# First layer's key parts and key stacks on ScalarE's DMA queue, the query's on the sync engine's, in a four-layer attention kernel with its order planned anew

## The chip, the cores and the metric

The kernel runs on all 8 cores of one Trainium2 chip. The time is that of the device in microseconds, for the slowest core. A profile is of one execution, and shows one core in full: the slowest.

## The reference, cut to what matters

The input is 2 batches of 1024 tokens of 128 features. A layer norm is followed by a transformer of 4 layers with 16 heads of 8 features, causal, with a relative position term and a 512-wide feed-forward part; beside it stands a small linear layer. Then come an attention with 16 heads of 64 features and a mixture of 8 experts (top 2) with a shared one.

```python
for l in range(4):
    xn = _ln(h, ln1_w[l], ln1_b[l])
    h = h + _attn(xn, ...)            # q.k + (q+u).r, shifted, masked, softmax, v, Wo
    fn = _ln(h, ln2_w[l], ln2_b[l])
    h = h + gelu(fn @ W1[l].T + b1[l]) @ W2[l].T + b2[l]
```

## The kernel before, in words

Four cores take one batch, and each computes the four layers for all 1024 tokens of it; only the last attention and the experts are divided among the cores. A layer is cut into 4 chunks `c` of 256 tokens; `k = 4 * layer + c` counts them from 0 to 15. Of each chunk a unit `u` is one group of 4 heads, 4 units to a chunk. Chunk `c` attends to the keys of chunks 0 to `c`, so the first layer's chunk 0 can work as soon as its own queries and keys are there.

**How a chunk gets its operands.** `N1` normalises (VectorE), `L1` transposes (TensorE) and scales (ScalarE), `Q` and `KV` project. Query, rotated query and key are each split into three bf16 parts that add up to the f32 value: `S1` and `S2` are ScalarE's conversions, `S1R` and `S2R` take the rests (VectorE for k below 2, GpSimd from k = 2). The parts then have to be spread from one layout over the partitions to another, and this goes through DRAM. `SW(k, a)` writes part `a`: one DMA of 128 KB for the two query tensors and one of 64 KB for the key. `SR(k, a)` waits until part `a` has landed in DRAM, and reads group `a` back in: into `qst` 2, 4 and 6 blocks of 8 rows for a = 0, 1, 2, and into `kst` 1, 2 and 3 blocks. A row is 4096 bf16, 8 KB, so the queries take 768 KB and the keys 384 KB a chunk, 1152 KB in 6 DMAs, after 576 KB written in 6. All 12 are issued by the sync engine (SP), which does nothing but wait and issue, strictly in the planned order.

**What runs on them.** `A(u, i)` makes scores without the last two rows, and VectorE takes each row's maximum (`mxa`, `mxb`). `MS` splits the maximum on GpSimd, `M` transposes it, `M2` copies it to `nm` (VectorE) and SP sends it into the last two rows of `qst`. `B(u, st)` makes the scores again with the maximum inside, ScalarE takes the exponential into `prob`, `PV` multiplies with the values. `A` runs up to 6 units ahead of `B`. The first `A` of a chunk waits for all 6 stack reads (`stack_in{c}`), and in layers 0 and 1 for the position rows (`POSR`), which in layer 0 are loaded by ScalarE's queue in 4 DMAs a chunk, and in layer 1 by SP's.

**What sets the order.** A planner, `make_plan`, lists the steps with their engines, guessed durations and dependencies, and `in_order` puts them one after another: it always takes the step whose possible start, less a bonus from the tables HEAD_START, BY_CHUNK, BY_K, CHUNK0 (k = 0), LAYER0 (k = 1 to 3) and LAYER3 (k from 12), is the smallest; in ties URGENCY decides. Every engine then issues its instructions in this one order, and waits on semaphores. In the planner's picture DMA issues of SP take an engine named DGE. `G0(c)` transposes the input of chunk c, `NB1(k)` adds a bias row to it on GpSimd after `G0`.

Of the kernel before, what the change touches and what calls it, by code (L numbers as in the profile page):

```python
# [25 lines left out]
NB, S, D = 2, 1024, 128  # L26
# [102 lines left out]
STACK_IN = 5.0  # L129
ROW_IN = 1.843  # L130
HOLD = 0.16
ENDED = 0.053
AHEAD_A = 6


# [86 lines left out]
def make_plan():  # L222
# [10 lines left out]
    def before(k, first, u):  # L233
# [191 lines left out]
def build(nc, x_d, wall_d, vc_d, vb_d, wt_d, fb_d, ld_d, da_d, lu_d, ua_d, rot_d, pos_d,  # L425
# [1372 lines left out]
```

## Time and profile before

| | |
|---|---|
| time, median of 3 runs | 840.87 us (840.68 to 842.46) |
| the profiled execution's own time | 841.39 us |
| its span on the slowest core | 839.6 us (the eight cores: 834.0 to 839.6) |
| outside of the span | 1.8 us |
| TensorE busy | 769.7 us, 92% of the span |
| VectorE, ScalarE, GpSimd busy | 579.0, 484.9, 150.1 us |
| DMA of the sync engine's queue | 41.67 MB, 18.1% of the 16 DMA engines' span |
| DMA of ScalarE's queue | 3.74 MB, 1.7% |

Matmuls are pipelined, and their ends are modelled, so a busy TensorE may still work at a low clock: the granted clock is a column of its own. The DMA share is that of the core's 16 DMA engines.

### The profile page before, as it was taken

Reading aid. Unit: us, or ns where it says so; the run is one execution under the profiler, and the core shown is the slowest. Engines: PE = TensorE matmul, PEld = TensorE weight load, DVE = VectorE, ACT = ScalarE, POOL = GpSimd, SP = SyncE. Lnnn points to the kernel's source line nnn. Section 1 sums busy time; section 2 is a strip of 40 time slices with the busy share of each in tenths; the row PEclk is TensorE's granted clock in tenths of the full one; section 3 lists DMA queues with packets and bytes.
Section 4 is the critical chain, followed back from the end, with each engine's and each line's share of the span. In section 5 each row is a group of like instructions: output and inputs, shape, how many; then the busy total and the mean of one; then the engine's idle time right before and its main releaser. Section 6 shows DMA issues by size and latency. Waiting matters only on the chain.

```text
span 839.6 us, 17721 instructions; the slowest of 8 cores (834.0 to 839.6 us)
## 1 busy us (share of the span) xinstructions
PE 769.7 (92%) x7226; PEld 506.0 (60%) x7226; DVE 579.0 (69%) x1401; ACT 484.9 (58%) x696; POOL 150.1 (18%) x297
## 2 busy tenths in 40 slices
PE   2679989999998999999998999999999999898998
PEld 2445655666665566666565556666566566554687
DVE  4679688676777788776787786577878623356744
ACT  2114656576556756566565656776665764467642
POOL 4230330211313231211223201212211001000000
PEclk8659999999999999999999999999999999999999
DMA  3951441020132412030121320140300111000011
GB/s 107 211 160 41 133 116 30 20 68 2 40 99 58 114 34 55 10 79 2 51 72 27 101 58 3 44 144 2 86 1 2 27 59 45 15 1 1 2 55 40
DMA packets 34512, 46.53 MB, mean 55 GB/s; under 512 B 5850, under 2 KB 30320, under 8 KB 31472
## 3 DMA queue, kind: packets, MB, share of 16 engines
q1 hardware_dynamic: 32416, 41.67, 18.1%
q10 hardware_dynamic: 2016, 3.74, 1.7%
q8 instruction: 57, 0.93, 0.5%
q14 instruction: 23, 0.19, 0.1%
HBM read 35.56 MB, written 9.57 MB: 54 GB/s over the span
## 4 chain that ended last, share of the span: by engine, by line
PE 75%; DVE 14%; ACT 5%; issue 3%; POOL 2%; DMA 0%; DVEq 0%; POOLq 0%; ACTq 0%
PE ctxb L1173 15%; PE scores L1144 12%; PE bank L1110 11%; PE bank L1215 4%; PE scores L1205 3%; DVE mxb L1504 3%; DVE mxa L1504 3%; PE scores L1150 3%; PE bank L1356 3%; PE bank L1119 3%; ACT prob L942 2%; PE bank L1079 2%; PE scores L1331 2%; PE bank L1251 2%; PE bank L1341 2%
## 5 line engine op out<-in xcount | busy, mean ns | idle before, releaser
L942 ACT ACTIVATE prob<-scores 128x1024 f32<-128x1024 f32 x320 | 286.9, 937 | 185.2 <-PE scores L1144 104.3
L1504 DVE TENSOR_REDUCE mxa<-bank 128x1 f32<-128x512 f32 (+3 forms) x352 | 207.2, 633 | 49.4 <-PE bank L1119 48.5
L1110 PE MATMUL bank<-kst,qst 96*128 96x512 bf16 (+1 forms) x640 | 190.3, 348 | 8.0 <-DMA kst<-scr 2.3
L1144 PE MATMUL scores<-qst,kst 98*128 98x256 bf16 (+1 forms) x1280 | 187.1, 263 | 2.1 <-ACT prob L942 1.1
L1504 DVE TENSOR_REDUCE mxb<-bank 128x1 f32<-128x512 f32 x256 | 164.3, 681 | 34.0 <-PE bank L1110 33.4
L1173 PE MATMUL ctxb<-prob,vst 128*18 128x256 f32 (+1 forms) x2560 | 152.4, 361 | 0.0
L1144 PEld LDWEIGHTS scores<-qst,kst 98*128 98x128 bf16 x1280 | 118.4, 98 | 41.5 <-ACT prob L942 5.9
L1110 PEld LDWEIGHTS bank<-kst,qst 96*128 96x128 bf16 x640 | 59.8, 99 | 68.6 <-issue 25.3
L1173 PEld LDWEIGHTS ctxb<-prob,vst 128*18 128x18 f32 x2560 | 60.1, 97 | 67.1 <-issue 31.1
L1119 PE MATMUL bank<-identb,bmask 128*128 128x128 bf16 (+2 forms) x352 | 88.9, 252 | 0.0
L1150 PE MATMUL scores<-bmask,identb 128*128 128x256 bf16 x256 | 67.3, 275 | 0.0
L823 POOL TENSOR_SCALAR vare<-mv 128x2 f32<-128x2 f32 x40 | 10.1, 253 | 241.9 <-DVE mv L1421 241.6
L849 POOL TENSOR_SCALAR mxs<-mxa 128x8 bf16<-128x8 f32 x64 | 15.2, 237 | 177.3 <-DVE mxa L1511 102.3
L1114 PE MATMUL bank<-kst,qst 96*128 96x128 bf16 x256 | 41.9, 226 | 1.0 <-DVE vst L1493 0.3
L1048 PE MATMUL bank<-ident,xn 128*128 128x128 f32 x72 | 15.9, 304 | 28.5 <-DVE xn L1427 27.3
L1119 PEld LDWEIGHTS bank<-identb,bmask 128*128 128x128 bf16 x352 | 35.6, 101 | 4.7
L1432 DVE TENSOR_TENSOR h<-bank,h 128x256 f32<-128x256 f32 x32 | 13.5, 422 | 30.0 <-PE bank L1215 23.6
L1205 PE MATMUL scores<-x2t,wall 128*128 128x256 f32 x128 | 31.6, 390 | 1.9 <-ACT x2t L876 1.8
L1215 PE MATMUL bank<-wall,hid 128*128 128x128 f32 x256 | 31.9, 278 | 1.5 <-DVE mxa L1504 0.6
L1215 PEld LDWEIGHTS bank<-wall,hid 128*128 128x128 f32 x256 | 29.9, 192 | 3.2 <-issue 1.6
L834 POOL TENSOR_TENSOR h<-h,vb 128x256 f32<-128x256 f32 x32 | 23.8, 743 | 44.1 <-DVE xn L1427 30.1
L1048 PEld LDWEIGHTS bank<-ident,xn 128*128 128x128 f32 x72 | 7.8, 146 | 38.2 <-DVE xn L1427 26.1
(195 smaller groups left out, 1041.4 us busy)
## 6 DMA issues: line engine op xcount, KB each, us to landing
scr<-parts SPq DMA_DIRECT2D x48, 128.0 KB, 1.9
qst<-scr SPq DMA_DIRECT2D x16, 384.0 KB
qst<-scr SPq DMA_DIRECT2D x16, 256.0 KB
wall<-in_moe SPq DMA_DIRECT2D x14, 224.0 KB, 2.5
scr<-parts SPq DMA_DIRECT2D x48, 64.0 KB, 2.3
kst<-scr SPq DMA_DIRECT2D x16, 192.0 KB
qst<-scr SPq DMA_DIRECT2D x16, 128.0 KB
kst<-scr SPq DMA_DIRECT2D x16, 128.0 KB
```

The costliest lines, as they stand in the source:

```text
L834: pool.tensor_tensor(h[:, span(k), :], h[:, span(k), :], row, ALU.add).then_inc(s("bias_added"), 1)
L942: act.activation(prob[:, e % PBUF, :, 0:w], scores[n % 2][:, :, 0:w], ACT.Exp, scale=SCALE0).then_inc(s("scores_free"), 1)
L1110: mm = pe.matmul(out[:, 0:whole].rearrange("p (j t) -> p j t", t=CW), queries, kst[0:KDOT, l % 2, k0 // CW:(k0 + whole) // CW, head, :], s ...
L1114: mm = pe.matmul(out[:, whole:w], queries, kst[0:KDOT, l % 2, (k0 + whole) // CW, head, 0:w - whole], start=first_here, stop=not diagonal)
L1119: mm = pe.matmul(b[:, 0:n * w].rearrange("p (y t) -> p y t", y=n)[:, :, w - P:], bmask[:, :], identb[:, :].unsqueeze(1).to_broadcast([P, n ...
L1144: mm = pe.matmul(scores[n % 2][:, r, 0:w], kst[0:KMAX, l % 2, st // TPC, g * GH + r, st % TPC * P:(st % TPC + 1) * P], qst[0:KMAX, c, g * ...
L1150: mm = pe.matmul(scores[n % 2][:, r - 1:r + 1, 0:P], identb[:, :], bmask[:, :].unsqueeze(1).to_broadcast([P, 2, P]), start=False, stop=True)
L1173: mm = pe.matmul(ctxb[32 * r:32 * r + 2 * SLOT, CW - w:CW], both, prob[:, n % PBUF, r, 0:w], start=(st == 0 and not g % 2), stop=(st == ke ...
L1205: mm = pe.matmul(scores[n % 2][:, m, :], wall[:, k // NC % 2, W1 + m * P:W1 + (m + 1) * P], x2t[:, k % 2, :], start=True, stop=True)
L1215: mm = pe.matmul(b[:, x * P:(x + 1) * P], hid[:, m, x * P:(x + 1) * P], wall[:, k // NC % 2, W2 + m * P:W2 + (m + 1) * P], start=(m == 0), ...
L1356: mm = pe.matmul(b[y * HD1:(y + 1) * HD1, 0:P], v1[:, t, head * HD1:(head + 1) * HD1], pt[i][:, t * P:(t + 1) * P], start=(t == 0), stop=( ...
L1504: ins = dve.tensor_reduce(out, bank_of(step)[:, 0:n * w].rearrange("p (h t) -> p h t", h=n), AX_X, ALU.max)
```

## The change

In layer 0 (k = 0 to 3) the key's half of `SW` and `SR` leaves the sync engine. Two new steps, `SWK` and `SRK`, are issued by ScalarE: 3 writes of the key's parts and 3 reads of the key's stack a chunk, 24 DMAs in all. `SR` and `SRK` both wait for both queues' writes of their part. The bytes are the same. Nothing changes for k from 4 on in what is issued by whom. The tables of the planner have new numbers throughout, so the order of all steps on all engines may differ.

```diff
         for a, made in enumerate(("S1", "S2", "S2R")):
             step(("SW", k, a), u, [("DGE", .8)], [(made, k)] + ([("SW", k, a - 1)] if a else []))
-            step(("SR", k, a), u, [("DGE", .75)], [(("SW", k, a), 3.0)] + ([("SR", k, a - 1)] if a else []))
+            if k < NC:
+                step(("SWK", k, a), u, [("ACT", .5)], [(made, k)] + ([("SWK", k, a - 1)] if a else []))
+                step(("SRK", k, a), u, [("ACT", .6)],
+                     [(("SW", k, a), 3.0), (("SWK", k, a), 3.0)] + ([("SRK", k, a - 1)] if a else []))
+            step(("SR", k, a), u, [("DGE", .75)],
+                 [(("SW", k, a), 3.0)] + ([(("SWK", k, a), 3.0)] if k < NC else []) + ([("SR", k, a - 1)] if a else []))
...
                 deps += [(("SR", k, len(GROUPS) - 1), STACK_IN)]
+                deps += [(("SRK", k, len(GROUPS) - 1), STACK_IN)] if k < NC else []
...
                     load(scr[k, 2 - a:4 + a:1 + 2 * a].rearrange("n p t -> p n t"), parts[:, buf, 0:2, a],
                          f"part{a}_out{buf}")
-                    load(scr[k, 6 + a], parts[:, buf, 2, a], f"part{a}_out{buf}")
+                    if k >= NC:
+                        load(scr[k, 6 + a], parts[:, buf, 2, a], f"part{a}_out{buf}")
...
-                    load(kst[row:row + 2 * keys * HD0 - 1:2, l % 2, c].rearrange("p h t -> p (h t)"),
-                         rows_of[6 * HD0:(6 + keys) * HD0], f"stack_in{c}")
+                    if k >= NC:
+                        load(kst[row:row + 2 * keys * HD0 - 1:2, l % 2, c].rearrange("p h t -> p (h t)"),
+                             rows_of[6 * HD0:(6 + keys) * HD0], f"stack_in{c}")
...
+                if kind == "SWK":
+                    _, k, a = step
+                    if a == 0:
+                        if fresh(act, "part1", SPLIT1[("S1", k)] + 1):
+                            act.wait_ge(s("part1"), SPLIT1[("S1", k)] + 1)
...
+                    load(scr[k, 6 + a], parts[:, k % 2, 2, a], f"part{a}_out{k % 2}")
+                if kind == "SRK":
+                    _, k, a = step
+                    if fresh(act, f"part{a}_out{k % 2}", 32 * (k // 2 + 1)):
+                        act.wait_ge(s(f"part{a}_out{k % 2}"), 32 * (k // 2 + 1))
...
+                    load(kst[row:row + 2 * keys * HD0 - 1:2, k // NC % 2, k].rearrange("p h t -> p (h t)"),
+                         rows_of[6 * HD0:(6 + keys) * HD0], f"stack_in{k}")
```

Of the tables only a few entries are told here. The bonus of a step is the sum of its entries for its k; it is in the planner's microseconds, and a larger one has the step taken earlier.

```
                                     before                              after
L1, k = 2   (HEAD+BY_CHUNK+BY_K+LAYER0)  1.02 + 0.23 - 0.12 + 5.70 = 6.83    1.13 + 0.05 - 0.12 + 1.64 = 2.70
SW, k = 2   (the same)                   0.41 - 1.17 - 0.51 + 1.91 = 0.64    0.21 - 2.31 - 0.51 + 0.11 = -2.50
NB1, k = 2  (the same)                   1.65 - 1.70 + 0.10 + 2.95 = 3.00    1.60 - 1.86 + 0.10 + 1.66 = 1.50
MS, unit 0  (with CHUNK0 for LAYER0)     0.06 + 0.00 + 0.00 + 0.23 = 0.29    0.09 + 0.00 + 0.00 + 0.50 = 0.59
```

ENDED, a delay after the last TensorE part of a bank's use, goes from 0.053 to 0.033, and FIRST, a bonus of the first steps, from 0.01 to 0.471.

## Rows read from the trace of the kernel before

**Rows 1.** Busy time, granted clock (PEclk), DMA share and GB/s by stretch, core 2.

```profile
0.00:20.00 20.00, 5.25 (x18) 3.66 (x18) 9.86 (x36) 4.54 (x8) 9.92 (x25) 0.91 0.39 107
20.00:40.00 20.00, 11.77 (x52) 8.43 (x52) 12.46 (x33) 3.39 (x5) 4.24 (x6) 0.58 0.88 210
40.00:60.00 20.00, 14.35 (x73) 6.97 (x71) 15.46 (x39) 1.27 (x3) 7.38 (x17) 0.59 0.65 170
...
100.00:120.00 20.00, 17.72 (x164) 10.85 (x162) 17.73 (x43) 12.27 (x16) 7.79 (x10) 0.97 0.52 147
...
700.00:840.00 140.00, 126.65 (x985) 92.70 (x983) 72.19 (x206) 72.08 (x157) 0.93 (x2) 0.98 0.08 24
sum 840.00, PE 769.68 PEld 505.99 DVE 578.96 ACT 484.91 POOL 150.09; mean PE 54.98 PEld 36.14 DVE 41.35 ACT 34.64 POOL 10.72
```

**Rows 2.** Waits of TensorE over the whole span: total, times, longest.

```profile
PE bank L1048 <- DVE xn L1427: 27.3, 14, 9.2
...
PE bank L1110 <- DMA kst<-scr: 2.3, 1, 2.3
```

**Rows 3.** The chain of work that ended last, 44 to 58 us: start, length, what.

```profile
44.33 9.41 issue
53.78 0.72 POOL h L834
...
55.76 2.65 DMA qst<-nm
```

**Rows 4.** Timeline of TensorE: start, length, instruction, idle before and its releaser.

```profile
31.65 0.69 PE L1048 MATMUL bank<-ident,xn 128*128 128x128 f32 x2 [7.52 <-DVE xn L1427]
...
44.92 0.39 PE L1110 MATMUL bank<-kst,qst 96*128 96x256 bf16 x1 [2.31 <-DMA kst<-scr]
...
53.01 0.69 PE L1048 MATMUL bank<-ident,h 128*128 128x128 f32 x2
...
58.45 0.61 PE L1144 MATMUL scores<-qst,kst 98*128 98x256 bf16 x2 [0.58 <-DMA qst<-nm]
```

**Rows 5.** Timeline of VectorE, the maxima of chunks 0 and 1.

```profile
38.98 4.86 DVE L1504 TENSOR_REDUCE mxa<-bank 128x2 f32<-128x512 f32 x8
45.56 8.59 DVE L1504 TENSOR_REDUCE mxa<-bank 128x1 f32<-128x384 f32 x16 [1.72 <-PE bank L1119]
```

**Rows 6.** Timeline of SP's DMA issues, chunks 0, 1 and 3.

```profile
25.48 0.75 SPq L694 DMA_DIRECT2D kst<-scr  x1
...
26.82 4.17 SPq L694 DMA_DIRECT2D scr<-parts  x6
33.51 0.53 SPq L694 DMA_DIRECT2D qst<-scr  x1
...
37.37 0.74 SPq L694 DMA_DIRECT2D kst<-scr  x1
...
111.51 0.76 SPq L694 DMA_DIRECT2D kst<-scr  x1
```

**Rows 7.** Issues of parts and stacks, 16 to 66 us: ns minimum, median, maximum; time to landing.

```profile
L694 SPq DMA_DIRECT2D scr<-parts x18: 359/464/573, 16.2 to 44.8; - x18
...
L694 SPq DMA_DIRECT2D kst<-scr x9: 592/737/924, 21.4 to 53.7; - x9
...
DMA to landing us min/median/max: 2.1/4.7/8.8
```

**Rows 8.** DMA busy tenths in 40 slices of the stretch from 34 to 60 us.

```profile
DMA  8895599689998769899985941100098968930007
```

**Rows 9.** Timeline of ScalarE around chunk 3's stack, with its idle time.

```profile
104.81 1.94 ACT L942 ACTIVATE prob<-scores 128x1024 f32<-128x1024 f32 x2 [2.45 <-PE scores L1144]
...
112.55 1.94 ACT L942 ACTIVATE prob<-scores 128x1024 f32<-128x1024 f32 x2 [2.34 <-PE scores L1144]
...
124.53 1.02 ACT L942 ACTIVATE prob<-scores 128x1024 f32<-128x1024 f32 x1 [4.80 <-PE scores L1150]
```

More of the change, by code:

```diff
@@ new lines @@
+CHUNK0 = {'IN': -16.82, 'FIRST': 18.81, 'ROT': 18.63, 'POSR': -3.63, 'DENSE': 1.52, 'LOAD': 30.37, 'SX': 18.65, 'AX': 1.21, 'G0': 0.73, 'N1': 3.61, 'NB1': 9.18, 'L1': 20.74, 'Q': -2.01, 'KV': 19.81, 'S1T': 15.3, 'S1': -0.63, 'S1R': 20.64, 'S2': 9.89, 'S2R': -0.28, 'SW': 9.4, 'SWK': -1.16, 'SRK': 0.33, 'SR': -0.02, 'A': 0.18, 'MS': 0.5, 'M': 0.35, 'M2': -0.35, 'B': -0.15, 'E': 4.78, 'T': 0.55, 'X': 10.64, 'O': 0.08, 'N2': 15.21, 'NB2': -3.08, 'L2': -0.74, 'F1': 0.61, 'F2': 0.78, 'W': -23.54, 'NR': 0.22, 'RT': 14.15, 'LW': -0.43, 'G1': 0.6, 'RAW': -22.72, 'L2W': -8.78, 'KP': 1.93, 'VP': -1.01, 'OWT': 5.94, 'GATE': -9.78, 'QP': 2.88, 'OWR': -9.15, 'S': 4.26, 'EX': -0.62, 'TP': 0.08, 'CV': 0.33, 'XA': 0.36, 'XT': 0.44, 'ROUTE': 0.98, 'WT': -12.03, 'Y': -1.13, 'UP': -1.02, 'DN': 0.26, 'ML': 15.53}
@@ new lines @@
+LAYER0 = {'IN': 7.95, 'FIRST': -11.58, 'ROT': -3.38, 'POSR': 8.55, 'DENSE': 5.67, 'LOAD': 6.03, 'SX': -0.79, 'AX': 0.1, 'G0': 0.04, 'N1': -0.29, 'NB1': 1.66, 'L1': 1.64, 'Q': 0.42, 'KV': 0.09, 'S1T': 1.27, 'S1': 2.53, 'S1R': -1.85, 'S2': -0.25, 'S2R': 10.74, 'SW': 0.11, 'SWK': -0.01, 'SRK': -0.08, 'SR': -2.53, 'MS': 0.02, 'M2': -0.07, 'PV': -0.03, 'E': -0.26, 'T': -0.09, 'X': 6.0, 'O': -0.02, 'N2': -0.07, 'NB2': 8.41, 'F1': -0.6, 'F2': 0.47, 'W': 10.25, 'NR': 8.68, 'RT': -2.97, 'LW': 0.07, 'G1': 0.18, 'RAW': 14.13, 'L2W': -21.58, 'KP': -0.36, 'VP': 0.13, 'OWT': -0.98, 'GATE': -5.5, 'QP': 4.53, 'OWR': -10.6, 'S': 0.12, 'EX': -1.24, 'CV': 0.01, 'XA': -0.07, 'XT': -0.18, 'ROUTE': 0.31, 'WT': 16.57, 'Y': -7.57, 'UP': 0.18, 'DN': 0.6, 'ML': -1.57}
@@ new lines @@
+LAYER3 = {'IN': 17.44, 'FIRST': -9.15, 'ROT': 3.57, 'POSR': -1.0, 'DENSE': -3.95, 'LOAD': -14.61, 'SX': 11.49, 'AX': 3.82, 'G0': -9.16, 'N1': -0.29, 'NB1': -3.67, 'L1': 0.5, 'Q': 0.05, 'KV': 0.08, 'S1T': -3.98, 'S1': 0.69, 'S1R': -1.66, 'S2': 0.11, 'S2R': 3.57, 'SW': 1.64, 'SWK': -2.14, 'SRK': 9.24, 'SR': -0.12, 'MS': 16.69, 'M': 0.13, 'M2': -0.01, 'PV': -0.01, 'E': 14.13, 'T': -0.19, 'X': 0.11, 'N2': 0.29, 'NB2': 5.29, 'L2': -0.31, 'F1': -0.16, 'F2': 1.24, 'W': 9.27, 'NR': -4.61, 'RT': 8.81, 'LW': 3.4, 'G1': -2.97, 'RAW': -13.44, 'L2W': -4.32, 'KP': 2.87, 'VP': -1.15, 'OWT': -9.56, 'GATE': 7.18, 'QP': 14.93, 'OWR': -0.48, 'S': 10.07, 'EX': 2.8, 'TP': 5.95, 'CV': -5.3, 'XA': -6.11, 'XT': -4.14, 'ROUTE': 3.61, 'WT': -4.28, 'Y': -1.19, 'UP': 0.19, 'DN': -7.3, 'ML': -10.51}
@@ L131 @@
 HOLD = 0.16
-ENDED = 0.053
+ENDED = 0.033
 AHEAD_A = 6
@@ L897, in _ @@
                     load(rot[:, :, cols(c)], rot_d[:, :, cols(c)], f"rot_in{c}")
+                if kind == "SWK":
[3 more added lines that the diff above has]
+                            act.wait_ge(s("part1"), SPLIT1[("S1", k)] + 1)
+                    if a == 1:
+                        if fresh(act, "part2", SPLIT2[("S2", k)] + 1):
+                            act.wait_ge(s("part2"), SPLIT2[("S2", k)] + 1)
+                    if a == 2:
+                        if fresh(act, f"part3_{k % 2}", k // 2 + 1):
+                            act.wait_ge(s(f"part3_{k % 2}"), k // 2 + 1)
+                    load(scr[k, 6 + a], parts[:, k % 2, 2, a], f"part{a}_out{k % 2}")
[3 more added lines that the diff above has]
+                        act.wait_ge(s(f"part{a}_out{k % 2}"), 32 * (k // 2 + 1))
+                    rows_of = scr[k].rearrange("n (d h) t -> (n d) (h t)", d=HD0)
+                    _, _, keys, row = GROUPS[a]
+                    load(kst[row:row + 2 * keys * HD0 - 1:2, k // NC % 2, k].rearrange("p h t -> p (h t)"),
+                         rows_of[6 * HD0:(6 + keys) * HD0], f"stack_in{k}")
                 if kind == "POSR" and not step[1]:
```

13 lines of the change are left out of this document (5 added, 8 removed).

## The prediction

> **What bounds the kernel now.** I read the busy time by stretch first. TensorE is busy 769.68 of 840 us [rows 1], so it idles 70.3 us. In the first 60 us it is busy 5.25 + 11.77 + 14.35 = 31.4 us, so 28.6 us of the idle time lie there, and the granted clock is 0.58 and 0.59 from 20 to 60 us: the idle time also has TensorE work near the lower of its two levels (0.5 of full speed, 1.2 GHz of 2.4). The other 780 us hold only 70.3 - 28.6 = 41.7 us of idle TensorE, 13.35 of them after 700 us. So the kernel is bound by TensorE from about 60 us on, and by the production of the first operands before that. Whatever moves the first `B` earlier moves the end with it; whatever only moves a transfer after 60 us does not.
>
> I read the waits of TensorE next, to see who holds it [rows 2]. The largest is for normalised tiles (27.3 us), most of it in the start. Only one 2.3 us wait is for a key stack. The timelines give its place: TensorE stands until 44.92 for chunk 1's stack [rows 4]. VectorE, which takes the maxima, stood idle 1.72 us for the same cause: chunk 0's maxima end at 38.98 + 4.86 = 43.84, chunk 1's begin at 45.56 and last until 54.15 [rows 5]. Then comes the path of the row maxima (GpSimd, TensorE, VectorE, a DMA of 2.65 us) [rows 3], and `B` begins at 58.45 [rows 4].
>
> The chain of waits also shows what the order does there. For 9.41 us GpSimd waits, then adds the bias row of chunk 2 at 53.78 (`NB1(2)`), and only then begins with `MS` [rows 3]. `NB1(2)` waited for `G0(2)`, which TensorE reaches at 53.01, behind all the `A` of chunk 1 [rows 4]. The maxima of chunk 0 had been ready since 43.84. So up to 10 us before `B`'s real start its first four units had their maxima, and the order kept them back.
>
> **The change, part 1: fewer issues on the path of chunk 1's stack.** The sync engine begins chunk 1's six stack reads at 33.51 and ends at 37.37 + 0.74 = 38.11, that is 4.60 us [rows 6]. Three key reads of 0.737 leave it [rows 7]: 3 x 0.737 = 2.2 us. The wait for the written part that stands before them ends one write sooner, 0.46 us [rows 7]. So the last read can be issued about 2.7 us sooner. But the last read was issued by 38.11 and landed at 44.92, 6.8 us later, and the DMA engines are busy eight or nine tenths in most slices of 34 to 45 us [rows 8] and 0.88 of 20 to 40 us [rows 1]. The 1152 KB of a chunk's stack alone take 1.152 MB / 0.210 MB/us = 5.5 us at the rate of that stretch. There the transfers are the bound rather than the issue. The gain in landing is thus between 0 (bytes alone) and 2.7 us (issue alone), and what the end sees of it is capped at VectorE's idle time, 1.72 us.
>
> The new tables move two things in the same stretch. `L1(2)` loses 4.1 of its bonus. In the trace it stands ahead of the first `A`, and holds TensorE 7.52 us until 31.65 [rows 4], while chunk 0's stack had been asked for by 25.48 + 0.75 = 26.23 [rows 6]. If the stack landed by the median 4.7 us [rows 7], it was there at 30.9, so `A` can begin 0.7 us sooner, and up to 31.65 - 26.23 - 2.1 = 3.3 us sooner by the shortest landing. And `SW(2)` loses 3.1, so chunk 2's writes would compete later with chunk 1's reads. Either lifts the cap: 1.72 + 0.7 = 2.4, at most 1.72 + 3.3 = 5.0. I take 1.3 us for part 1, about half of the way from nothing to the lifted cap of 2.4, since the engines are nearly full; bounds 0 and 2.7.
>
> The Trainium skill, DMA: Bandwidth & Descriptors, section "Issuing engines are not separate DMA queues", says that DMAs from different issuing engines share the same 16 engines, and that using several issuers saves only the issuing time. The busy slices agree with it as far as they go. By it alone the landing moves by nothing where the transfers are the bound, and the sum below loses its 1.3; by issue times alone it would be 2.7.
>
> **Part 2: the order before the first `B`.** `NB1(2)` loses 1.5 of bonus and `MS` of unit 0 gains 0.3, so they approach each other by 1.8. If `MS` of chunk 0 comes before it, `B` can begin from 43.84 + (58.45 - 54.15 = 4.30) = 48.1. It is then limited by what else is to be done: 8.59 us of maxima, at which TensorE works too. What could be filled is at most the gap from the end of the maxima to `B`, 4.30 us. But the planner takes a step by its possible start, VectorE's for `MS`, and TensorE's for `A`, which in its picture is nearly always sooner; this holds until `A` is six units ahead, and it stays so. And a key stack asked for on another engine has the planner believe chunk 1's `A` can begin sooner, which speaks against an early `MS`. So I take 0.7 of 4.30; bounds 0 and 4.3.
>
> **Part 3: what ScalarE pays.** It gets 24 issues: 12 x 0.464 + 12 x 0.737 = 14.4 us [rows 7], 3.6 us a chunk. For chunks 0 to 2 ScalarE's emptiness hides it (busy 3.39 + 1.27 = 4.7 of the 40 us from 20 to 60 [rows 1]); without that cover the 10.8 us would delay `S1` and `S2` and the stacks with them. Chunk 3 is another matter. Its reads are issued up to 111.51 + 0.76 = 112.27 [rows 6], when ScalarE has the exponentials to do. It is busy 12.27 of 100 to 120 us, VectorE and TensorE 17.7 each [rows 1]. Its own idle pieces there are 2.45, 2.34 and 4.80 us [rows 9], which would hide the 3.6 us. The new waits are worse than the issues: `SRK` has ScalarE itself wait until a part has landed in DRAM, 4.7 us in the median after its issue [rows 7], and the exponentials stand behind it, and `PV` and the next `B` on TensorE behind those. The plan keeps 3.0 us between them. The last wait would be 4.7 - 3.0 = 1.7 us, inside an idle piece of 2.3 or more if it falls there. I take a loss of 0.3; bounds 0 and three landings of 4.7 less idle pieces of 9.6, 4.5 us.
>
> **Part 4: chunks 2 and 3 on the sync engine.** It is freed of 3.6 us a chunk. TensorE has no wait for their stacks [rows 2], so I cost it at nothing, hidden by `A` running ahead; without the cover it would be a gain of up to 2.7 us a chunk.
>
> **Part 5: the order of everything else.** Neither rows nor diff show what the new tables do with 41.7 us of idle TensorE after 60 us. The repeated part of it that an order can touch is the wait for normalised tiles: of its 27.3 us, 7.52 stand in rows 4 and 9.24 is the very first, which nothing precedes (9.2 as the longest [rows 2]), so 27.3 - 16.7 = 10.6 us are in other places. The new order can win a good part of it or lose as much again. I take a gain of 2.0, a fifth of it; bounds a gain of 6 and a loss of 5, about half of 10.6 to either side.
>
> **The sum.** 1.3 + 0.7 - 0.3 + 0 + 2.0 = 3.7 us. Against the profiled execution's own 841.39 (span 839.6 and 1.8 around it) that is 837.7. The median of the runs is 0.5 below that execution, so 837.2 us.
>
> **The rivals.**
> Absorbed: the transfers take the same time whoever issues them, and the order brings as much as it loses. For it: rows 8. Against it: the 4.60 us train of issues, and the order kept back at 53.78. Time: 840.9, chance 0.17. The Trainium skill's rule named above would have this part of it true, the first.
>
> The order opens the start: `MS` of chunk 0 comes before `NB1(2)`. Then part 2 gives its 4.3 instead of 0.7, and `A` begins sooner. For it: 10 us in which ready maxima lie still. Against: the planner's rule of choice. Time: 837.2 - 3.6 = 833.6, chance 0.19.
>
> ScalarE held by a landing: `SRK` of chunk 3 comes too early in ScalarE's order. Each of its three waits is then up to 4.7 us with exponentials behind it, 14.1 in all, less the idle pieces 2.45 + 2.34 + 4.80 = 9.6: 4.5 us, and with no gain from part 5 and 2.0 from parts 1 and 2, 840.9 + 4.5 - 2.0 = 843.4. It decides from waits that sum to more than the 9.6 of idle time. For it: ScalarE never waited for a DMA before. Against: only one chunk of the sixteen falls in a busy ScalarE. With a worse order of the later layers it would be more. Chance 0.22.
>
> The forecast, 834.8 to 839.2, has 0.42.
>
> **How the numbers follow.** The bounds of the parts are gains of 2.7, 4.3, 0, 0, 6 and losses of 0, 0, 4.5, 0, 5; all at once is unlikely either way. The range reaches to the start-opened case below (833.6, with 1.6 more for part 5) and a little past the held ScalarE above (843.4): 832.0 to 844.0; 0.08 lie below it and 0.10 above. The likeliest case's own range is 834.8 to 839.2. A measurement of this kernel can tell about 0.2%, 1.7 us, from no change. Faster by more: all of the forecast, the open start, and a little of the others, 0.64. Within 0.2%: most of the absorbed case, 0.15. Slower: 0.21.
>
> **What the profile after would show.** Part 1: `kst<-scr` on ScalarE's queue for k below 4, and the first `A` of chunk 1 at 43.6 or so instead of 44.92; at 44.9 again, the absorbed rival holds. Part 2: the first `B` at about 56.5; near 52 to 54, the start was opened. Part 3: no idle time of ScalarE ended by a DMA from 90 to 125 us, or a short one; over 2 us with TensorE idle in step is the third rival. Part 5: idle TensorE after 60 us near 39.7 instead of 41.7. The prediction would be wrong if the order of the later layers changed by more than 6 us either way, which no row here can exclude.

## The result and the profile after

The changed kernel takes 852.36 us in the median, the kernel before 841.15 us beside it: a ratio of 1.0115 [1.0099, 1.0131], 9.7 us slower. 837.2 had been forecast, with 844.0 as the upper end. In two of the five runs of the changed kernel one die worked at a lower clock (882.77 and 932.85 us); such runs are left out of every ratio here, while they still count in the medians, so the ratio gives 9.7 us where the two medians differ by 11.2.

Where the time went shows first in the busy time by stretch (core 5, the slowest, span 850.5 us; columns as in [rows 1]: TensorE, its weight loads, VectorE, ScalarE, GpSimd, then granted clock, DMA share, GB/s).

```profile
20.00:40.00 20.00, 11.32 (x51) 7.94 (x52) 12.61 (x31) 3.15 (x6) 5.15 (x6) 1.00 0.69 182
40.00:60.00 20.00, 12.99 (x67) 7.17 (x64) 14.87 (x35) 1.69 (x2) 6.66 (x16) 0.69 0.67 166
60.00:80.00 20.00, 16.38 (x136) 10.71 (x137) 13.29 (x32) 7.35 (x11) 3.98 (x10) 0.80 0.32 87
80.00:100.00 20.00, 16.96 (x147) 10.75 (x146) 13.93 (x32) 10.74 (x14) 5.32 (x7) 0.91 0.22 61
100.00:120.00 20.00, 19.35 (x195) 12.44 (x193) 15.08 (x37) 11.20 (x16) 2.81 (x6) 1.00 0.56 141
120.00:160.00 40.00, 34.97 (x325) 22.07 (x324) 27.87 (x67) 22.95 (x30) 9.50 (x16) 0.96 0.22 56
...
200.00:700.00 500.00, 479.68 (x4880) 307.68 (x4879) 361.76 (x850) 324.04 (x418) 98.91 (x194) 1.00 0.17 49
```

Before, TensorE was busy 14.35 us from 40 to 60 and 17.72 from 100 to 120 [rows 1]; the two stretches between had 19.61 and 18.77, and 120 to 160 had 38.84. So TensorE now idles more in four of the five stretches from 40 to 160 us, and the clock is lower from 60 to 100 us (before 0.90 and 1.00). In the 500 us from 200 on it is busy 478.56 before and 479.68 after: nothing is lost there. From 165 us to the end TensorE idles 34.5 us before and 34.3 after, in the mean of the eight cores. The new idle time lies ahead of 165 us. Idle TensorE after 60 us, which the forecast put at 39.7, is 46.5 us up to 850 us on this core.

The timeline of TensorE (start, length, instruction, idle before and its releaser) at the four places of [rows 4]:

```profile
33.13 0.69 PE L1078 MATMUL bank<-ident,xn 128*128 128x128 f32 x2 [7.53 <-DVE xn L1457]
...
44.74 0.61 PE L1144 MATMUL bank<-kst,qst 96*128 96x128 bf16 x4 [4.27 <-DVE turned L1513]
...
49.72 0.37 PE L1140 MATMUL bank<-kst,qst 96*128 96x256 bf16 x1 [0.95 <-issue]
...
62.37 0.61 PE L1174 MATMUL scores<-qst,kst 98*128 98x256 bf16 x2 [2.00 <-DMA qst<-nm]
```

`L1(2)` is 1.5 us later than before, chunk 1's `A` 4.8 us (49.72 against 44.92) and the first `B` 3.9 us (62.37 against 58.45), on the slowest core of each. A new wait of 4.27 us stands in the middle. VectorE's timeline, to set against [rows 5], names its cause on this core:

```profile
43.42 0.48 DVE L1510 TENSOR_SCALAR w<-bank,vc 128x256 f32<-128x256 f32 x1 [3.60 <-DMA rot<-in_rot]
...
50.34 8.59 DVE L1534 TENSOR_REDUCE mxa<-bank 128x1 f32<-128x384 f32 x16 [0.66 <-PE bank L1149]
```

VectorE waits for the rotation table of chunk 2 (`rot`), and chunk 1's maxima begin at 50.34, not at 45.56 [rows 5]. This wait stands on four of the eight cores only (1.25, 1.34, 3.03 and 3.60 us). On all eight a second one stands right ahead of chunk 1's `A`, 0.95 to 5.21 us and 2.8 in the mean, where before had 0 to 2.3 and 1.2. It is longest where nobody waited for `rot` (core 7), and the profile names no releaser for it there:

```profile
48.75 0.37 PE L1140 MATMUL bank<-kst,qst 96*128 96x256 bf16 x1 [5.21 <-issue]
```

What `A` needs at that place are chunk 1's stacks and its position rows. ScalarE's timeline on core 5 shows who kept the table and the position rows back (ACT are its computations, ACTq its DMA issues):

```profile
33.86 0.57 ACT L884 ACTIVATE xt<-bank,vc 128x256 f32<-128x256 f32 x1 [4.16 <-PE bank L1078]
34.29 0.33 ACTq L893 DMA_DIRECT2D scr<-parts  x1
...
35.34 0.56 ACTq L893 DMA_DIRECT2D scr<-parts  x1
35.94 0.88 ACTq L893 DMA_DIRECT2D rot<-in_rot  x1
37.65 2.32 ACTq L893 DMA_DIRECT2D kst<-scr  x2
40.00 5.55 ACTq L893 DMA_DIRECT2D kst<-in_pos  x8
49.78 0.84 ACT L956 ACTIVATE parts<-w 128x768 bf16<-128x768 f32 x1 [15.08 <-DVE vst L1523]
```

Chunk 1's second and third key part, ready at 29.7 and 31.6 us, stand in ScalarE's order behind `L1(2)`, which waited 4.16 us for TensorE, and go out at 34.29 and 35.34. The load of `rot` for chunk 2 stands behind them, at 35.94; before, it went out at 19.74. The position rows of chunk 1 stand behind all of these, at 40.00; before, they went out at 32.38. Chunk 2's first conversion (`S1`) runs at 49.78 instead of 39.15. And the sync engine reads chunk 2's last part very late, at 72.08 instead of 53.03:

```profile
34.28 5.42 SPq L700 DMA_DIRECT2D qst<-scr  x3
...
72.08 0.53 SPq L700 DMA_DIRECT2D qst<-scr  x1
```

One part of the path got shorter. `NB1(2)`, behind which `MS` stood in before [rows 3], is now done at 34.33, at the first `A` (34.13), and `MS` no longer waits for it. GpSimd's timeline:

```profile
34.33 0.72 POOL L842 TENSOR_TENSOR h<-h,vb 128x256 f32<-128x256 f32 x1 [1.89 <-PE bank L1078]
...
55.06 0.25 POOL L857 TENSOR_SCALAR mxs<-mxa 128x8 bf16<-128x8 f32 x1
```

`MS` begins 3.9 us ahead of the end of chunk 1's maxima (50.34 + 8.59 = 58.93); before, it began behind it. Over the eight cores the end of chunk 1's maxima is 3.7 us later than before (57.2 against 53.5), and from there to the first `B` it takes 2.4 us instead of 3.8. The first `B` is late because chunk 1 is late, not because of the path behind the maxima.

One account over all eight cores of each profiled run is used below. It has, as means: the start of the first `B`; TensorE's idle time from there to 165 us; and an estimate of what the lower clock took in that stretch, as busy time times (1 - granted clock), summed over eleven equal pieces.

| kernel | first `B` | idle to 165 | clock to 165 | span |
|---|---|---|---|---|
| before | 57.3 | 6.7 | 2.7 | 836.7 |
| after | 59.6 (+2.3) | 10.3 (+3.6) | 4.7 (+2.0) | 846.4 (+9.7) |

Of the 9.7 us, 7.9 are in these three; 1.8 stay unassigned. Such a remainder of 1 to 3 us is in every run below, so the account ranks causes rather than closing a sum.

### The profile page after: what moved, and what is told of

Read it like the earlier page. It is cut to its first block, busy times and chain, and to the rows that moved or that the text cites. A ratio compares the mean times of both kernels' runs of the same rounds, so it can differ in the third digit from the quotient of the medians.

```text
span 850.5 us, 17720 instructions; the slowest of 8 cores (843.1 to 850.5 us)
## 1 busy us (share of the span) xinstructions
PE 773.4 (91%) x7226; PEld 507.0 (60%) x7226; DVE 578.2 (68%) x1401; ACT 487.9 (57%) x696; POOL 150.1 (18%) x297
## 4 chain that ended last, share of the span: by engine, by line
PE 63%; DVE 12%; ACT 5%; issue 1%; POOL 0%; DVEq 0%
PE ctxb L1203 12%; PE scores L1174 11%; PE bank L1140 9%; DVE mxb L1534 4%; PE bank L1245 3%; PE scores L1235 3%; PE bank L1386 3%; PE bank L1149 2%; PE scores L1180 2%; DVE mxa L1534 2%; PE scores L1361 2%; PE bank L1292 2%; PE bank L1371 2%; PE bank L1281 2%; ACT prob L972 2%
## 5 line engine op out<-in xcount | busy, mean ns | idle before, releaser
L1140 PE MATMUL bank<-kst,qst 96*128 96x512 bf16 (+1 forms) x640 | 192.6, 347 | 8.8 <-issue 2.7
L842 POOL TENSOR_TENSOR h<-h,vb 128x256 f32<-128x256 f32 x32 | 23.7, 742 | 61.1 <-DVE xn L1457 57.2
L956 ACT ACTIVATE parts<-w 128x768 bf16<-128x768 f32 x16 | 13.5, 846 | 35.0 <-DVE vst L1523 21.7
```

The source lines that it names most:

```text
L842: pool.tensor_tensor(h[:, span(k), :], h[:, span(k), :], row, ALU.add).then_inc(s("bias_added"), 1)
L1140: mm = pe.matmul(out[:, 0:whole].rearrange("p (j t) -> p j t", t=CW), queries, kst[0:KDOT, l % 2, k0 // CW:(k0 + whole) // CW, head, :], s ...
```

## The experiments

No kernel here leaves out any of the computation. Each is before or after with steps moved in the list that the planner returns, or with the key's DMAs given to one engine or the other; `put(x, y)` takes step x out and sets it right behind step y. Ratios are to before on the same chip; 0.001 is 0.84 us.

### Queue and order apart

**e1_queue_only.** Before's order, with the key's steps right behind the query's.

```diff
+for _k in range(NC):
+    for _a in range(len(GROUPS)):
+        PLAN.insert(PLAN.index(("SW", _k, _a)) + 1, ("SWK", _k, _a))
+        PLAN.insert(PLAN.index(("SR", _k, _a)) + 1, ("SRK", _k, _a))
```

> The order of before, untouched, with the queue part of the change alone: each key write follows its query write, each key read its query read, on ScalarE's queue (k = 0 to 3). Theory (the loss of 11 us is the new order's: it puts the rotation load of chunk 2 behind key reads on ScalarE, and is worse from the first B to 165 us): 838 to 843 us, since here the rotation load stands behind only the reads of chunk 0. Rival (ScalarE's waits for landings and the second queue cost by themselves): 846 us or more, with idle time of ScalarE or VectorE ended by a DMA.

845.77 us, 1.0052 [1.0032, 1.0071]: the queues alone cost 4.4 us. Two rows of TensorE's timeline and one of the chain of waits (core 2):

```profile
45.25 0.28 PE L1141 MATMUL bank<-kst,qst 96*128 96x256 bf16 x1 [2.32 <-DMA kst<-scr]
...
61.16 0.61 PE L1175 MATMUL scores<-qst,kst 98*128 98x256 bf16 x2 [3.15 <-DMA qst<-nm]
```

```profile
55.89 5.22 DMA qst<-nm
```

Chunk 1's stack is no earlier: 45.25 against 44.92 [rows 4]. Three rows of core 2, SP's and ScalarE's, show why this doesn't tell whether the transfers or the issues were the limit:

```profile
32.27 2.88 SPq L701 DMA_DIRECT2D qst<-scr  x3
...
39.47 0.84 ACT L957 ACTIVATE parts<-w 128x768 bf16<-128x768 f32 x1 [6.21 <-DVE vst L1524]
39.50 0.76 ACTq L894 DMA_DIRECT2D kst<-scr  x1
```

The sync engine is through with chunk 1's reads at 35.15 instead of 38.11. But the last key read stands in ScalarE's order behind chunk 2's first conversion, which waits for VectorE until 39.47, so it is issued 2.1 us later than before (37.37 [rows 6]), and on every core within 0.03 us of that conversion. The stack was asked for later, not sooner.

The row maxima were sent at 55.89, practically as before (55.76 [rows 3]), but took 5.22 us instead of 2.65. ScalarE's position rows of chunk 3, issued at 42.44 before, now go out from 49.70, behind its new waits and reads. The busy time by stretch of e1 (core 2) has their transfers around the maxima:

```profile
50.00:53.00 3.00, 3.00 (x14) 1.35 (x14) 3.00 (x8) 0.00 (x0) 0.00 (x0) 0.50 0.93 207
53.00:56.00 3.00, 1.30 (x6) 0.50 (x4) 1.49 (x4) 0.38 (x1) 1.78 (x6) 0.50 1.00 161
56.00:59.00 3.00, 1.24 (x5) 0.42 (x4) 1.75 (x10) 0.00 (x0) 2.34 (x9) 0.50 0.58 148
```

Before, the DMA share of these three was 0.07, 0.93 and 0.35. e8 below moves these rows ahead, and TensorE's wait for the maxima falls from 1.3 to 0.2 us in the mean of the cores.

**e2_order_only.** After's order, every DMA on the sync engine.

```diff
+PLAN = [_s for _s in PLAN if _s[0] not in ("SWK", "SRK")]
```

> The order of after without the key's steps; the sync engine issues key writes and reads as in before. Theory: the start loses less, as the rotation load of chunk 2 no longer stands behind waits for landings, but the 7.0 us between the first B and 165 us stay: 846 to 849 us. Rival (the queue is the cost): 840 to 842 us.

853.61 us, 1.0146 [1.0130, 1.0162]: the order alone costs 12.3 us. Its first `B` is at 60.2 in the mean, later still than after's 59.6, though no key stands on ScalarE and no core waits for `rot`. TensorE waits 1.1 to 3.8 us for `kst<-scr` ahead of chunk 1's `A` on all eight cores, and on four of them another 3.5 to 4.0 us ahead of chunk 0's. So the late start is the order's as well, and not only the queues'. The same edit of the queues that costs 4.4 us in before's order gives about 2.6 back in after's (1.0146 to 1.0115, intervals that just touch). Its price isn't its own; it depends on what stands around it.

### Which stretch of the order

Splices: the steps of one plan up to a point, then those of the other in its order.

```diff
+PLAN = START + [_s for _s in PLAN if _s not in START]
```

**e3_start_of_before** (before's up to the first `B`, then after's; chunk 3's keys on ScalarE), **e4_start_of_after** (after's up to the first `B`, keys of chunks 0 to 2 on ScalarE; then before's), **g3_before_to_130** (before's for its first 320 steps, to about 125 us, then after's, all on the sync engine), **h1_rest_of_after_sp** (e3 with chunk 3 on the sync engine too).

> Everything up to the first B in the order and with the queues of before, everything behind it in the order of after, chunk 3's keys on ScalarE. Theory: the first B at 58.5 us as in before, then 7.0 us lost until 165 us: 848 us, less whatever the earlier last stack read of chunk 2 (here it stays in the start) gives back, down to 844. If the start were the whole cause: 841.

> Everything up to the first B in the order and with the queues of after, everything behind it in the order of before, chunk 3's keys on the sync engine. The last stack read of chunk 2 and the position rows of chunk 3, which after had left for later, come directly ahead of the first B. Theory: the first B at 62.4 us, 3.9 us later than before, and the rest as in before: 845 us. If the start were the whole cause: 852.

> Order and queues of before for the first 320 steps of the plan (until about 125 us), the order of after behind them, all keys on the sync engine. Theory (after's order loses between the first B and 125 us): 841 to 842 us, as before. Rival (it loses in 125 to 165 us, where the busy table shows 5.0 us of idle TensorE against 2.5): 843.5 us or more.

> As e3_start_of_before (start of before, rest in after's order; 1.0033 of before), but with chunk 3's keys on the sync engine. If the 2.8 us of e3_start_of_before were chunk 3's keys on ScalarE: 841.5 us, as before. If they are the order of the steps between the first B and 125 us: 844 us, unchanged.

| | us | ratio | what it has of after |
|---|---|---|---|
| e4 | 848.27 | 1.0084 [1.0063, 1.0105] | the start: 7.1 us |
| h1 | 844.75 | 1.0040 [1.0026, 1.0055] | the order from the first `B` on: 3.4 us |
| e3 | 844.06 | 1.0033 [1.0020, 1.0047] | the same and chunk 3's keys: 2.8 us |
| g3 | 841.88 | 1.0001 [0.9991, 1.0012] | the order from about 125 us on: 0.1 us |

7.1 + 2.8 = 9.9, against the 9.7 of after: the two pieces add up within their intervals (1.8 us to either side for e4, 1.1 for e3), and the remaining 700 us, where most of the new numbers of the tables act, cost nothing that can be measured. The waits of TensorE in e4 (core 3, 55 to 85 us: total, times, longest) show that the start sends its bill on past the first `B`:

```profile
PE bank L1139 <- DMA qst<-scr: 2.6, 1, 2.6
PE scores L1173 <- DMA qst<-nm: 1.7, 1, 1.7
```

Over the cores its first `B` is 3.0 us later, and 4.2 us come behind it, with this wait of 2.6 for chunk 2's late stack among them. In h1 the first `B` is where it was (57.2). Its loss is a series of small waits; TensorE's timeline has them (core 3):

```profile
70.62 0.44 PE L1083 MATMUL bank<-ident,xn 128*128 128x128 f32 x2 [0.58 <-DVE xn L1462]
71.72 1.13 PE L1114 MATMUL bank<-xt,wall 128*128 128x256 f32 x4 [0.66 <-ACT xt L889]
...
82.73 0.44 PE L1218 MATMUL bank<-ident,osb 128*128 128x128 f32 x2 [0.61 <-ACT osb L985]
83.91 0.44 PE L1225 MATMUL bank<-ident,att 128*128 128x128 f32 x2 [0.74 <-DVE att L1571]
90.94 0.41 PE L1083 MATMUL bank<-ident,xn 128*128 128x128 f32 x2 [1.69 <-DVE mxb L1539]
...
121.38 0.69 PE L1225 MATMUL bank<-ident,att 128*128 128x128 f32 x2 [1.24 <-DVE att L1571]
```

With 0.27, 0.30, 0.33, 0.21 and 0.18 left out here they sum to 6.81 us from 60 to 122 us; before's waits there are 0.33, 0.37, 0.21, 0.23, 0.30, 0.17, 0.60, 0.75 and 0.74, 3.70 us (core 2). Over the eight cores TensorE is busy 55.0 us in this stretch, against 57.6 before: 2.6 of the 3.4 us, and the clock's share is 0.8 more. After has the same waits, 6.83 us in all, 4.4 us later up to 95 us and about 6 behind it (core 5):

```profile
75.05 0.44 PE L1078 MATMUL bank<-ident,xn 128*128 128x128 f32 x2 [0.58 <-DVE xn L1457]
...
87.16 0.44 PE L1213 MATMUL bank<-ident,osb 128*128 128x128 f32 x2 [0.61 <-ACT osb L980]
...
95.37 0.62 PE L1078 MATMUL bank<-ident,xn 128*128 128x128 f32 x2 [1.69 <-DVE mxb L1534]
```

So what part 5 of the forecast stood for can be read off row by row, once there is a kernel with that order to read.

### Which chunk's queue

**g1_chunk3_keys** and **g2_first_three**: e1 divided, k = 3 alone, and k = 0 to 2 with chunk 3's position rows put ahead of the waits. **e8_queue_pos3_early**: e1 with that step alone.

```diff
 g1   for _k in (3,): ...the insertions of e1
 g2   for _k in (0, 1, 2): ...; put(("POSR", 0, 3), ("S2", 2))
 e8   for _k in (0, 1, 2, 3): ...; put(("POSR", 0, 3), ("S2", 2))
```

> The order of before, the queue part of the change for chunk 3 alone. Theory (in e1_queue_only ScalarE stood 2.6 us at 103.4 to 106.0 us for GpSimd's third part, which the key write behind it needs, with exponentials behind that, and TensorE waited 1.4 us for a probability tile): first B as in before, 2 us lost by the second feed-forward part, 843.3 us. Rival (ScalarE has idle time to spare there): 841.3 us.

> The order of before, the queue part for chunks 0 to 2 alone, position rows of chunk 3 early as in e8_queue_pos3_early. Theory: e8_queue_pos3_early (4.1 us slower than before) less chunk 3's 2 us: 843 us, and the first B about 1 us later than before's, since ScalarE's own loads wait behind landings. If the split gains anything where no exponential is held: under 841.

> As e1_queue_only (order of before, keys on ScalarE's queue), with chunk 3's position rows moved ahead of the waits for chunk 2's landings: issued at about 44.6 us instead of 49.7. Theory (in e1_queue_only the first row maxima landed 2.7 us late because those rows and the key reads had been pushed in front of them): first B at about 57 us instead of 59.5 in the median of the cores, and 842 to 843 us instead of 845.8. Rival (the cost is that of ScalarE's waits between 60 and 165 us): no change from 845.8.

g1: 843.50 us, 1.0026 [1.0014, 1.0038]; g2: 842.88, 1.0023 [1.0014, 1.0033]; e8: 845.38, 1.0046 [1.0030, 1.0061]. So 2.2 and 1.9 us, and 3.9 together. The position rows ahead of the waits bring the first `B` 1.3 us forward in the mean (59.5 to 58.2), and the end by 0.4, which the intervals don't separate. ScalarE's and TensorE's timelines of g1 (core 4) show chunk 3's part:

```profile
101.57 0.39 ACTq L894 DMA_DIRECT2D scr<-parts  x1
102.00 1.51 ACT L973 ACTIVATE prob<-scores 128x1024 f32<-128x1024 f32 x2 [2.58 <-POOL parts L639]
```

```profile
103.08 0.90 PE L1204 MATMUL ctxb<-prob,vst 128*18 128x256 f32 x16 [1.40 <-ACT prob L973]
```

ScalarE waits 2.58 us, on every core, for GpSimd's third part, since it must issue that part's write, and two exponentials whose scores are ready stand behind; TensorE then waits 1.40. It is the form of the third rival, but the wait is that of `SWK`, not of `SRK`: the reads never held it.

### Repairs in after's order

**e5_rot_early** moves `rot` ahead; **e6_keys_pos_early** also chunk 1's key writes and position rows; **e7_last_read_early** only the late read; **h2_chunk2_early** is e5 with chunk 2's projections, conversions and writes earlier; **h3_chunk3_on_sync** takes chunk 3's keys off ScalarE; **h4_all_repairs** is h2, e7 and h3 together.

```diff
 e5   put(("ROT", 2), ("IN", 2))
 e6   put(("ROT", 2), ("IN", 2)); put(("SWK", 1, 1), ("SW", 1, 2))
      put(("SWK", 1, 2), ("SWK", 1, 1)); put(("POSR", 0, 1), ("L1", 2))
 e7   put(("SR", 2, 2), ("SR", 2, 1))
 h2   put(("ROT", 2), ("IN", 2)); put(("Q", 2), ("A", 0, 1)); put(("S1T", 2), ("Q", 2))
      put(("KV", 2), ("A", 1, 0)); put(("S1", 2), ("A", 1, 1)); put(("S1R", 2), ("A", 2, 2))
      put(("SW", 2, 0), ("A", 3, 2)); put(("S2", 2), ("A", 4, 0)); ...
 h3   PLAN = [_s for _s in PLAN if _s[0] not in ("SWK", "SRK") or _s[1] < 3]
```

> The kernel after, with one step moved: the rotation load of chunk 2 stands ahead of all key reads in ScalarE's order. If the wait of VectorE for it (3.6 us on the slowest core, 0 to 3.0 on the others) made the end late: 3 us faster than after, 849 us, and the first B 3 us earlier. Rival (chunk 1's operands are late anyway, and hold the same work a moment later): first B within 1 us of after's median over the cores, 59.4 us, and 851 to 852 us.

> As e5_rot_early, and the key writes of chunk 1's parts 1 and 2 stand ahead of L1(2) in ScalarE's order instead of behind it (there they were issued at 34.3 and 35.3 us, with the parts ready at 29.7 and 31.6), and the position rows of chunk 1 right behind L1(2) instead of behind all of chunk 1's key reads (40.0 us). Theory (ScalarE's own order makes chunk 1's operands late): chunk 1's maxima begin at 45.5 us instead of 48.6, and the time is 3 us under after's: 849. Rival (the number of bytes in flight is the limit): they begin at 48 or later, and nothing is gained over e5_rot_early.

> The kernel after, with one step moved: the sync engine issues the last query read of chunk 2 ahead of the row maxima and layer 1's position rows, at 56 us instead of 72.1. Theory: TensorE's wait of 1.7 us at its first use goes, with the stall before it: 2 us faster than after, 850 us. Rival: it collides with the row maxima's transfer, which it now stands in front of: no gain, or 1 us slower.

> As e5_rot_early, and chunk 2's projections, parts and writes moved to the places, relative to the A of chunks 0 and 1, that they had in before. Theory (the late chunk 2 makes TensorE idle between 60 and 80 us): chunk 2's parts are made at 40 us instead of 49, and the time is 2.5 us under e5_rot_early's 1.0093: 846.5 us. Rival (its writes then compete with chunk 1's reads, and the first B comes later by as much): 849 us.

> The kernel after, with chunk 3's keys back on the sync engine. If ScalarE's wait for GpSimd's third part costs here what it costs in before's order (2.2 us): 850 us. If after's order has room for it: 852 us.

> After's order with the moves of h2_chunk2_early, the last read of chunk 2 early as in e7_last_read_early, chunk 3's keys on the sync engine. If the costs found so far are all of it and add up, 842 to 844 us; if something else in after's order costs 3 us or more: 845 us or above.

| | ratio | chunk 1's maxima begin | first `B` | its wait for the maxima |
|---|---|---|---|---|
| after | 1.0115 [1.0099, 1.0131] | 48.6 | 59.6 | 1.0 |
| e5 | 1.0093 [1.0071, 1.0114] | 47.0 | 58.0 | 0.6 |
| e6 | 1.0107 [1.0083, 1.0132] | 46.3 | 58.0 | 1.8 |
| e7 | 1.0124 [1.0098, 1.0150] | | 60.2 | 1.8 |
| h2 | 1.0137 [1.0114, 1.0159] | 47.9 | 59.2 | 1.1 |
| h3 | 1.0128 [1.0110, 1.0146] | | 59.5 | 0.7 |
| h4 | 1.0136 [1.0118, 1.0154] | | 61.3 | 3.1 |

(Second column: median of the cores; the last two: means.) Only e5 and e6, both with `rot` early, come out below after, e5 by about 1.9 us; the intervals overlap, so this gain is not shown by the times. Their first `B` is 1.6 us earlier. e6 has chunk 1's maxima begin another 0.7 us earlier, and gives it back with 1.1 us more of waiting for the row maxima's DMA. What is moved ahead puts its transfers beside those 4 KB, and the repairs together (h4) make this wait 3.1 us. Chunk 3 on the sync engine brings nothing here (h3), though it brought 2.2 us in before's order. That chunk 2's lateness was the main cost, as h2 had it, fell. In h2 the profile names what chunk 1's `A` waits for, on all eight cores and for 3.1 to 4.5 us: its position rows, issued from 42.27 on behind the key reads. TensorE's timeline (core 7):

```profile
48.54 0.37 PE L1162 MATMUL bank<-kst,qst 96*128 96x256 bf16 x1 [4.46 <-DMA kst<-in_pos]
```

At the same place e5 still waits 2.3 to 4.8 us, without a named releaser, and e6, which issues the rows ahead of the key reads, 2.4 us at most. So the position rows behind the key reads are a likely part of after's late chunk 1; no run moves them alone.

### An earlier `B`, and chunk 3's preparation

**g4_maxima_early**, in before's order and queues: the maxima of chunk 0 are split, transposed and sent before chunk 2's bias row, and `B` starts at once. This is the second rival without the change around it.

```diff
+_last = ("A", 4, 3)
+for _u in (0, 1, 2, 3):
+    put(("MS", _u), ("S2R", 2) if _u == 0 else ("MS", _u - 1))
+    put(("M", _u), _last)
+    put(("M2", _u), ("M", _u))
+    _last = ("M2", _u)
+put(("MS", 4), ("A", 5, 7)); put(("MS", 5), ("MS", 4)); put(("B", 0, 0), ("MS", 5))
```

> The order of before with the row maxima of chunk 0's four units sent off during chunk 1's A, and the first B directly behind the last A of chunk 1, ahead of G0(2) and NB1(2). Nothing else is changed. The forecast's second rival said 4.3 us at most for this: first B at 53 us instead of 56.8 in the median of the cores, 837 to 838 us. If VectorE bounds the stretch from 60 to 80 us, it is given back: 841.

842.14 us, 1.0016 [1.0006, 1.0027]. The first `B` is 3.4 us earlier in the mean (53.9), the end 1.3 us later. By the account the idle time is 2.0 and the clock's share 1.9 us more. The busy time by stretch of core 4 has it:

```profile
50.00:55.00 5.00, 5.00 (x28) 2.66 (x27) 5.00 (x10) 0.00 (x0) 0.43 (x2) 0.53 0.47 133
55.00:60.00 5.00, 2.06 (x22) 1.41 (x19) 3.13 (x15) 1.90 (x3) 2.41 (x7) 1.00 0.86 225
60.00:65.00 5.00, 4.89 (x27) 2.06 (x28) 3.83 (x7) 0.00 (x0) 0.96 (x3) 0.66 0.50 135
```

`B` starts early, TensorE runs out of work from 55 to 60 us (busy 2.06 of 5), and the clock is at 0.66 in the next 5 us.

**i1_prep3_early** and **i2_rest_prep3_late** ask whether the 3.4 us of h1 are the place of chunk 3's norm, projections, first split and write: after has it behind `B(2, 1)`, before behind `X(0)`. i1 moves only that forward in before, i2 only that back in h1.

```diff
 i1   put(("G0", 3), ("B", 2, 1)); put(("N1", 3), ("PV", 1, 0)); put(("L1", 3), ("N1", 3)); ...
      put(("KV", 3), ("PV", 1, 1)); put(("S1", 3), ("KV", 3)); put(("S1R", 3), ("S1", 3)); ...
 i2   put(("N1", 3), ("X", 0)); put(("L1", 3), ("N1", 3)); put(("Q", 3), ("N2", 0)); ...
      put(("S1", 3), ("KV", 3)); put(("S1R", 3), ("S1", 3)); put(("SR", 3, 0), ("PV", 5, 2)); ...
```

> The order of before with one thing moved: the preparation of the first layer's chunk 3 (its transposes, norm, bias row, projections, first split and first write) is done right behind the first score step of unit 2, where after has it, and not behind the first projection X(0). Everything else, the start too, is before's, all DMAs on the sync engine. Theory 'chunk 3 too early' (about 3.4 us of after's loss come from this place): 843.0 to 845.0, ratio 1.002 to 1.005. Rival 'it is the rest of the order up to 125 us': 840.3 to 842.0, ratio 0.999 to 1.001.

> The counterpart: before's order until the first B, after's order behind it, all DMAs on the sync engine, but chunk 3's preparation put back behind X(0), as in before. The same kernel without the put-back took 1.0040 of before. Theory 'chunk 3 too early': 841.0 to 842.5, ratio 1.000 to 1.0015. Rival 'the rest of the order': 844 to 846, ratio 1.0035 to 1.006, as chunk 3's writes and reads are now late for its scores.

i1: 847.18 us, 1.0072 [1.0059, 1.0086]. i2: 848.78 us, 1.0084 [1.0072, 1.0097]. Both missed both theories on the slow side: forward it costs 6.1 us, and back again it costs 3.7 more than h1. i1's timelines of ScalarE and TensorE (core 7):

```profile
76.24 0.84 ACT L968 ACTIVATE parts<-w 128x768 bf16<-128x768 f32 x1 [2.33 <-DVE vst L1535]
76.99 0.37 ACT L992 ACTIVATE osb<-ctxb 128x256 f32<-128x256 f32 x1
```

```profile
77.41 0.44 PE L1225 MATMUL bank<-ident,osb 128*128 128x128 f32 x2 [1.73 <-ACT osb L992]
```

The conversion waits for VectorE, the copy of unit 0's context stands behind it, and TensorE behind that. After has the copy ahead of the conversion, so this 1.73 us is i1's own. i2's timelines and stretches (core 6):

```profile
88.02 0.84 ACT L978 ACTIVATE parts<-w 128x768 bf16<-128x768 f32 x1 [6.67 <-POOL w L648]
```

```profile
89.40 0.41 PE L1225 MATMUL ctxb<-prob,vst 128*18 128x128 f32 x8 [2.09 <-ACT prob L994]
```

```profile
85.00:90.00 5.00, 2.91 (x44) 1.36 (x43) 3.16 (x9) 1.33 (x2) 2.12 (x3) 1.00 0.03 10
90.00:95.00 5.00, 4.52 (x22) 3.13 (x21) 1.94 (x4) 4.18 (x6) 2.22 (x2) 0.58 0.37 108
95.00:100.00 5.00, 5.00 (x34) 3.25 (x36) 2.05 (x6) 3.47 (x6) 1.12 (x3) 0.74 0.02 6
```

The two waits of h1 at 70 to 72 us are gone and so is that of 1.69; in their place ScalarE waits 6.67 us with exponentials behind it, TensorE 2.09 at once, and then it works at a granted clock of 0.58 and 0.74 for 10 us (over the cores 0.50 to 0.90 in the first 5 of these, 0.74 to 1.00 in the second). The account gives i2 1.9 us more idle time than before and 3.6 us more at the low clock: here the clock costs more than the idle time ahead of it. One step of chunk 3 is therefore not "the" cause of the 3.4 us; each place that was tried brings waits of its own.

## Why the prediction was wrong

**What bounds the kernel.** That TensorE is the bound from about 60 us on, and the first operands before that, held. The sentence drawn from it, that whatever moves the first `B` earlier moves the end with it, failed: g4 moved it 3.4 us forward and the end 1.3 us back.

**The steps that failed.** Two terms of the sum have the wrong sign: part 1, which had chunk 1 earlier by 1.3 us and has it 3.7 us late, and part 5, a gain of 2.0 that is a loss of 3.4. Parts 1 and 2 together, the start, stood as a gain of 2.0; e4 measures a loss of 7.1, of which 3.0 are at the first `B` and the rest behind it. That is the largest error, 9.1 us.

**Part 1, gain 1.3.** Failed, at the step from "three key reads leave it" to "the last read can be issued about 2.7 us sooner". The sync engine's train did end 3.0 us sooner in e1, but the key reads had got into ScalarE's order, where the last one stood behind a conversion that waits for VectorE: it went out 2.1 us later, and chunk 1's `A` began at 45.25 against 44.92. The new steps on ScalarE also hold back the loads behind them. In e1 chunk 3's position rows came into the row maxima's 2.65 us, which became 5.22. In after `rot` of chunk 2 stood behind chunk 1's keys, a 3.60 us wait of VectorE on core 5 and none on four others, and so did chunk 1's position rows. `L1(2)`, which the lower bonus was to move behind the first `A`, stayed ahead of it: it began at 33.13 instead of 31.65, and the first `A` at 34.13 instead of 32.13. That the new order alone gives a late start too (e2) was in no term.

The Trainium skill, DMA: Bandwidth & Descriptors, section "Issuing engines are not separate DMA queues", has several issuers save issuing time only, since the 16 engines are shared. The trace of e1 agrees with the saved issuing time on the sync engine; whether the landing could have moved with it e1 can't show, since its last read was issued later.

**Part 2, gain 0.7.** The gain was there, by another way. The forecast read from the bonuses that `MS` and `NB1(2)` approach each other; in fact the new plan has `NB1(2)` ahead of all of `A`, although its bonus fell. From the end of chunk 1's maxima to the first `B` it takes 2.4 us instead of 3.8, a gain of 1.4 inside the bounds of 0 and 4.3. It is luck as far as the reason goes, and part 1's 3.7 us cover it: the first `B` is 2.3 us later in the mean.

**Part 3, loss 0.3.** In before's order it is 2.2 us for chunk 3 (g1), inside its bounds of 0 and 4.5, but seven times the 0.3; the step that missed is which wait would come last: the part's making on GpSimd, 2.58 us, not the landing. For chunks 0 to 2 "ScalarE's emptiness hides it" priced only the issues, 10.8 us, not the waits, and not what stands behind them: 1.9 us (g2). In after's order chunk 3 costs nothing that can be measured (h1 against e3, h3).

**Part 4, nothing.** Not tried by itself. The cover named, that TensorE doesn't wait for chunk 2's stack, was gone in e4: it waited 2.6 us.

**Part 5, gain 2.0.** Failed in its sign. From the first `B` to 125 us the order loses 3.4 us (h1), behind 125 us 0.1 (g3). It lies inside the part's bounds, 5 lost and 6 won; a point value of 2.0 on the winning side had no row behind it.

**The rivals.** None named the mechanism. The third, at 843.4, had the right sign and, in before's order, the right engine; the second had its condition come true, `NB1(2)` out of the way of `MS` in after and the first `B` 3.4 us earlier in g4, and neither made the kernel faster; the first, that the transfers take the same time whoever issues them, is not decided by e1. Of what the profile after would show, "no idle time of ScalarE ended by a DMA" held, and every other place came out on the late side.

**What stays open.** Which steps behind the first `B` would have to move to regain the 3.4 us: the waits are listed and the idle time has 2.6 us of it, but i1 and i2 show that they can't be taken away one by one. Why h2 costs 3.7 us more than e5 isn't in a single wait either: 1.2 us of it is the first `B`. How much of the 7.1 us of the start belongs to each of `rot`, the position rows and the order of chunk 2's work was not separated. And 1.8 of the 9.7 us are in none of the three terms. No kernel tried was faster than before.

## What to carry to other kernels

Price a DMA that is given to a computing engine by three things: its issue, the wait ahead of it, and everything that stands behind it in that engine's order, loads as well as computations; here the three together cost 4.4 us in one order, and the waits and what stood behind them are what the rows show of it. A new order of an in-order machine has no sign until its waits are read: keep the old one in one stretch and the new one in the other, and four splices tell in which 60 us the loss lies. An earlier start of the bound engine is worth something only when the work behind it is ready too.

## What was not expected of the hardware

- The DMA of the row maxima, 4 KB, took 2.65 us before [rows 3] and 5.22 us in e1, where 4 position loads had been issued from 49.70 on; over the cores of h4 TensorE waits 3.1 us for it. The same DMA has no fixed price.
- TensorE's clock can cost as much as the gap ahead of it. In i2 TensorE stood 2.09 us from 87.3 on, and was granted 0.58 and 0.74 in the next two stretches of 5 us, after 1.00 (and 0.66 in the 5 us before that); in g4 it was busy 2.06 of 5 us and then granted 0.66. The two levels are 1.2 and 2.4 GHz, so a stretch at 0.58 is mostly at the lower one. Not every gap is followed by it: in h1 TensorE waited 1.69 us until 90.94, and was granted 1.00 from 85 to 100. In after this share is 2.0 us more than before, in i2 3.6.
